# Field-interaction tower: the sums over products taken two units at a time instead of four

### Which function is being tuned?

```python
# e: [1024, 32, 64], gathered from 32 tables by ids
p, q = e[:, ROW_IDX], e[:, COL_IDX]            # 496 pairs i < j
z = jnp.einsum('bne,hne,bnh->bn', p, kernel, q)
h = jnp.concatenate([z, dense_ctx], axis=1)    # 512 columns
h = jnp.maximum(h @ W_top1 + b_top1, 0.0)
h = jnp.maximum(h @ W_top2 + b_top2, 0.0)
y = h @ W_top3
```

### What does the change do?

`BATCH_UNITS` goes from 4 to 2: `reduce_batch` runs 24 times a chunk instead of 12, each time for two units (4 matmuls of the program, 8 records), three units after the second of them. The slots of the product ring are freed, and waited for, in twos; the ring has 7 slots instead of 8. `HEAD_AT` counts in batches, so its factor is changed so that the pieces of the network stay behind the same units. The bank of `z_ps` is still copied after 32 and 48 summed units (`GROUP_BATCHES` is now 16).

```diff
-BIL_RING, PROD_RING, ROWS_RING, IN_RING = 3, 8, 3, 4
-BATCH_UNITS = 4
+BIL_RING, PROD_RING, ROWS_RING, IN_RING = 3, 7, 3, 4
+BATCH_UNITS = 2
 BATCHES = NS // BATCH_UNITS
 GROUP_BATCHES = 32 // BATCH_UNITS
 REDUCE_LAG = 3
...
-HEAD_AT = {reduce_unit((q + 1) * BATCHES + i + 1): (q, i) for q in range(CHUNKS - 1) for i in range(len(PIECES))}
+HEAD_AT = {reduce_unit((q + 1) * BATCHES + 2 * i + 3): (q, i) for q in range(CHUNKS - 1) for i in range(len(PIECES))}
```

### What does the profiler show before the change?

The page is one execution under the profiler, slowest core; times in us unless marked ns, Lnnn a source line. Parts: engine busy times, 40 slices in busy tenths (PEclk is TensorE's granted clock), DMA queues, the critical chain, the costliest instruction groups (busy, mean ns, idle before and its releaser), DMA issues.

```text
span 468.4 us, 9503 instructions
## 1 busy us (share of the span) xinstructions
PE 405.4 (87%) x3168; PEld 241.4 (52%) x3168; DVE 326.0 (70%) x354; ACT 265.6 (57%) x2085; POOL 241.9 (52%) x260
## 2 busy tenths in 40 slices
PE   0224899999979999999979999999979999999976
PEld 0113445455545556555545556555545656555555
DVE  1113588899977565799977565799977565799920
ACT  1000486659835655659835654659835654659841
POOL 5777777777777777777777777774000000000000
PEclk9999799999999999999999999999999999999999
DMA  5777871111111111111111111110000000000000
GB/s 127 166 167 165 191 209 27 29 28 25 30 27 29 28 27 29 27 27 30 26 29 29 26 29 28 26 29 18 2 1 2 2 1 1 1 1 3 1 1 0
DMA packets 13633, 19.28 MB, mean 41 GB/s; under 512 B 5584, under 2 KB 6928, under 8 KB 13584
## 3 DMA queue, kind: packets, MB, share of 16 engines
q1 hardware_dynamic: 5392, 10.27, 9.3%
q0 software_dynamic: 8192, 8.40, 9.0%
HBM read 18.65 MB, written 0.00 MB: 40 GB/s over the span
## 4 chain that ended last, share of the span: by engine, by line
PE 71%; DVE 11%; issue 9%; POOL 6%; DMA 2%; ACT 1%; DVEq 0%
PE bil L489 31%; PE z_ps L509 19%; PE bil L474 10%; POOL gathered L325 6%; PE side_ps L533 5%; DVE prod L418 4%; PE side_ps L538 2%; DVE prod L425 2%; DVE rows_prod L409 2%; PE bil L533 2%; DMA gathered<-in_tbl,ids_sb 1%; DVE inner L427 1%; DVE inner L429 1%; PE bil L538 1%; PE z_ps L523 1%
## 5 line engine op out<-in xcount | busy, mean ns | idle before, releaser
L343 ACT ACTIVATE rows_prod<-rows_prod 128x64 f32<-128x64 f32 x1024 | 245.1, 241 | 130.6 <-DVE rows_prod L409 130.4
L325 POOL DMA_INDIRECT gathered<-in_tbl,ids_sb x256 | 241.7, 944 | 80.4 <-issue 77.7
L418 DVE TENSOR_TENSOR prod<-bil,emb 128x1024 f32<-128x1024 f32 x160 | 190.2, 1216 | 58.0 <-PE bil L489 58.0
L489 PE MATMUL bil<-emb,k_sb 64*128 64x256 f32 x1536 | 201.1, 396 | 15.5 <-DVE emb L397 8.5
L343 ACT ACTIVATION_READ_ACCUMULATOR rows_prod<-rows_prod 128x1 f32 x1024 | 191.7, 187 | 0.0
L489 PEld LDWEIGHTS bil<-emb,k_sb 64*128 64x128 f32 x1536 | 143.7, 191 | 92.5 <-DVE prod L418 30.1
L509 PE MATMUL z_ps<-prod,sel_sb 128*32 128x512 f32 x704 | 92.3, 598 | 1.6 <-DVE prod L418 1.6
L409 DVE TENSOR_TENSOR rows_prod<-bil,gathered 128x1024 f32<-128x1024 f32 x64 | 77.6, 1213 | 22.8 <-PE bil L474 22.8
L474 PE MATMUL bil<-k_sb,emb 64*128 64x512 f32 x256 | 69.8, 623 | 3.3 <-DVE prod L418 3.3
L457 PE MATMUL bil<-ident_sb,gathered 64*128 64x64 f32 x256 | 14.8, 238 | 37.9 <-DMA gathered<-in_tbl,ids_sb 36.2
L509 PEld LDWEIGHTS z_ps<-prod,sel_sb 128*32 128x32 f32 x704 | 19.9, 109 | 48.3 <-issue 44.3
(11 more groups left out here) (25 smaller groups left out, 69.2 us busy)
## 6 DMA issues: line engine op xcount, KB each, us to landing
k_sb<-in_k_blocks SPq DMA_DIRECT2D x24, 256.0 KB, 4.9
gathered<-in_tbl,ids_sb POOLq DMA_INDIRECT x256, 2.5
k_sb<-in_k_blocks SPq DMA_DIRECT2D x8, 192.0 KB, 5.7
inner<-in_dense_rows SPq DMA_DIRECT2D x64, 1.0 KB
w_sb<-in_w SPq DMA_DIRECT2D x1, 1024.0 KB
k_sb<-in_k_blocks SPq DMA_DIRECT2D x8, 64.0 KB, 3.7
w_sb<-in_w SPq DMA_DIRECT2D x1, 512.0 KB
ids_sb<-in_ids SPq DMA_DIRECT2D x1, 128.0 KB, 2.1
```

The lines of the kernel that those rows point to most:

```text
L325: pool.indirect_dma_start(gathered[:, q % 2, t, field * EMBED:(field + 1) * EMBED], None, tables[field], bass.IndirectOffsetOnAxis(ap=ids_ ...
L343: last = act.activation(row, row, ACT.Copy, accum_out=z_rows[:, t, half, col + x:col + x + 1])
L418: dve.tensor_tensor(out, x_y[:, :, :], both.to_broadcast([P, 2, BANK]), ALU.mult)\
L489: last = pe.matmul(out[:, s, i * CHUNK:(i + 1) * CHUNK], k_sb[rows, n, :], e[rows, j, :], start=True, stop=True)
```

### What were the times without the change?

| | |
|---|---|
| time, median of 3 (lowest to highest) | 472.85 us (470.19 to 473.06) |
| the profiled execution: its time, its span | 470.26 us, 468.4 us |
| TensorE matmuls: busy, share | 405.4 us, 87%, 3168 instructions |
| VectorE: busy, share | 326.0 us, 70% |
| ScalarE: busy, share | 265.6 us, 57% |
| granted TensorE clock, mean of the span | 0.993 |
| bilinear matmuls of fields and inner units (L489) | x1536, 201.1 us |
| bilinear matmuls of batch units (L474) | x256, 69.8 us |
| selector matmuls (L509), from the product ring | x704, 92.3 us |
| selector matmuls (L509), from `inner` | x64, 28.5 us |

### What did the forecast say?

TensorE was taken to bound the kernel; about 12 us for added passages, less 7 us of waits for VectorE and 1 us at the end, made 4 us more, so 476.5 us, range 468 to 484.

### What happened to the run time?

The edit saved 3.4% of the run time.

The changed kernel takes 455.69 us (median of 4, 455.12 to 457.14) where the kernel before takes 472.96 us beside it (470.19 to 475.04): ratio 0.966, 95% interval 0.963 to 0.969. It is 17 us faster; 476.5 us had been forecast, with a range of 468 to 484. The two profiled executions took 470.26 and 456.08 us, so the traces hold 14.2 of these 17 us.

A forecast was written before the change was run, and what follows sets the result against it.

The forecast's parts named there:

- TensorE bounds the kernel: Where the change acts, TensorE was said to be the bound, busy for 87% of the span, with VectorE second at 70%.
- passages between the two kinds of matmul: On TensorE around each burst of sums: 0.17 + 0.08 = about 0.25 us, so 48 further bursts cost about 12 us.
- The ring of seven slots: Product ring: 7 slots said to be no tighter than 8, since slots come free in twos; no time charged.
- The end: After the last product: TensorE's 1.59 us wait would now take in the first two of four summed units, about 0.9 us saved.
- what can come back: TensorE's waits for VectorE to empty bilinear buffers: some 10 us lost, of which about 6 to 8 us should go.
- VectorE's backlog would be spread more evenly: At the bilinear buffers: shorter bursts spread the backlog, helping remove about 6 to 8 us of TensorE's waits.
- The strongest way to the other side: Four-unit bursts cause most waits for VectorE: some 14 us back, passages 8 us, near 466 us; faster by over 1%: 0.16.

### Why was the prediction wrong?

**The main cause.** Between the units, whose bilinear products TensorE makes and VectorE takes away, TensorE does the selector sums in bursts. For a burst it needs no buffer that VectorE has yet to empty, and the change spreads the bursts evenly, every 2 or 3 units instead of every 5 or 6. Undoing this spacing alone in the changed kernel (pairs of short bursts one unit apart; the ring, their number and length left as changed) brought the time from 455.7 back to 472.6 us. An undisturbed chunk, a quarter of the batch in 64 units, went from 101.83 back to 105.48 us, where it was 105.33 before the change. (Some 3 of these 17 us, as an estimate, go to two stretches of low clock that the profile of that kernel shows and that of the changed kernel does not.) That the sums then also come later is not the cause: with all bursts put off by two units but evenly spaced the kernel took 461.3 us.

How it works is read from both engines. In mid-run TensorE makes a unit every 0.89 us; VectorE takes about 1.14 us for its product (2.35 us for two), more for an inner unit. In a long run of units the three buffers fill and TensorE stops; in the sums that follow VectorE empties them and stops in its turn. The timeline of VectorE in the kernel before shows its stops (in brackets, us); TensorE's bursts there ended at 220.59, 227.10 and 235.87 us, and each stop ends 1.2 us after one:

```profile
221.77 2.36 DVE L418 TENSOR_TENSOR prod<-bil,emb 128x1024 f32<-128x1024 f32 x2 [0.42 <-PE bil L489]
...
228.28 1.23 DVE L418 TENSOR_TENSOR prod<-bil,emb 128x1024 f32<-128x1024 f32 x1 [0.76 <-PE bil L489]
...
237.06 2.35 DVE L418 TENSOR_TENSOR prod<-bil,emb 128x1024 f32<-128x1024 f32 x2 [1.29 <-PE bil L489]
```

In the same part of the changed kernel they are more, but short:

```profile
218.25 1.23 DVE L409 TENSOR_TENSOR rows_prod<-bil,gathered 128x1024 f32<-128x1024 f32 x1 [0.56 <-PE bil L474]
...
222.04 1.23 DVE L418 TENSOR_TENSOR prod<-bil,emb 128x1024 f32<-128x1024 f32 x1 [0.30 <-PE bil L489]
...
225.82 1.23 DVE L418 TENSOR_TENSOR prod<-bil,emb 128x1024 f32<-128x1024 f32 x1 [0.29 <-PE bil L489]
...
230.34 2.36 DVE L418 TENSOR_TENSOR prod<-bil,emb 128x1024 f32<-128x1024 f32 x2 [0.44 <-PE bil L489]
```

That VectorE's speed is the other half of it was shown by leaving out half of its fields products, in both kernels: the advantage of two units at a time fell from 3.5 us a chunk to -0.55 us.

**What was right.**

- TensorE bounds the kernel, and passages between the two kinds of matmul cost it time. 48 more bursts had been priced at 12 us, 0.25 us each. With half of the fields products left out, so that VectorE holds TensorE up less, 12 more a chunk cost 2.7 us, so an estimate for the four chunks is 4 x 2.7 = 11 us. That the size came out so near is partly luck: some 0.10 us of the 0.25 was waiting, as told below, and the 0.14 us by which two short bursts are longer than one long one had been left out.
- The ring of seven slots is no tighter: the kernel before with that ring took 472.3 us, ratio 1.002.
- The end: from the last bilinear matmuls to the turning it was 450.73 - 445.40 = 5.33 us, now 436.57 - 432.09 = 4.48, so 0.85 us saved where 0.9 had been said.

**The step that failed** is the term "what can come back", sized at some 10 us in which TensorE waits for VectorE, of which 6 to 8 would go. The third chunk became 3.5 us shorter although its passages cost 2.7 us more, so about 6.2 us of waits went from it. The four chunks together became 14.1 us shorter and paid some 11 us; without the 0.85 us at the end, about 24 us of waits went, as an estimate, where 7 had stood in the sum. (The sum also had a slip: 4 us more than 472.85 are 476.85, not 476.5.) That VectorE's backlog would be spread more evenly was named, with the right sign, but put down to shorter bursts, where it was their spacing. The size was off by more than three times, for these reasons.

- It was sized from one row of waits, that of the weight loads of fields units (30.1 us), of which a third to a half was taken as lost. Weight loads run beside matmuls (busy for 241 and 405 us of a span of 468), and their rows do not measure the loss: all rows of weight loads that wait for VectorE fell only from 70 to 67 us. The matmuls' own waits for VectorE, which had not been counted, fell from 21 to 8 us; the largest of them, 8.5 us before and 5.1 after, is for embeddings that VectorE copies and not for an emptied buffer. More was hidden. In a chunk of the kernel before, 5.62 us were open idle time, and a further 3.1 us lay in units and transposes that held the engine longer than in the same kernel with half of the fields products left out (64.64 against 61.53 us).
- One of the hidden waits was booked as a passage. The unit ahead of a burst held TensorE 1.06 us against 0.89 in mid-run, and these 0.17 us were priced as a passage; in the changed kernel such a unit mostly holds it 0.96 us. So some 0.10 of the 0.17 us was waiting.
- The other side was not looked at. VectorE waited 58.0 + 22.8 us for bilinear products, in stops that follow the bursts; its timeline would have shown that the two engines stop in turn. That these rows then shrank by 16.1 us adds no evidence of its own: VectorE's work is the same and the span 14.1 us shorter, so its idle time has to shrink by about as much.

**The strongest way to the other side** had been given as 466 us, for the case that the long bursts cause most of the waits. That rival was the nearest, and still too small. Its wording was not quite right either: the kernel before with its long bursts cut in two halves one unit apart took 476.5 us. It was the long runs of units between the sums that cost, not the length of a burst.

The Trainium skill, "Perfetto Trace Analysis", section "Optimization Strategy", says that the same gap repeating on the engine that should be saturated can mean too little SBUF or PSUM for the next tile. The trace of the kernel before agrees in part: a wait of 0.58 us for a buffer that VectorE has to empty recurs at the same place of each of the first three chunks, and three buffers of two banks are what TensorE can run ahead by. The longest one that recurs so, of 2.55 us, is for embeddings and not for a buffer. More buffers weren't tried; evenly spaced work got most of it without them.

**Left open.** Long bursts split with three units between their halves took 466.2 us, and the evenly spaced sums put off by two units 461.3 us, not 455.7. Some 3 us of both are low clock at the ends of two chunks; what the rest is (the halves left close together in two places of a chunk, later sums) wasn't separated. The 3 us by which the medians differ more than the profiled executions are in no trace either. Most executions of the kernel before recorded a mean granted clock of 0.982 to 0.989, the profiled one 0.993, so low clock may be part of it.

### What carries over to other kernels?

Where a producer engine runs ahead of its consumer through a few buffers, and also has work that doesn't need them, spread that work evenly and finely, even at a price for each burst: here about 0.23 us was paid for each of 48 further bursts, and about 24 us of waits went. Before pricing such a change, read the waits in both directions, and compare how long the same group holds the engine in disturbed and undisturbed places: a wait of a tenth or two of a microsecond shows as a longer group, not as idle time. Splitting without spacing paid the price here and got nothing.

### What did the runs show of the hardware?

TensorE's clock fell at the ends of some chunks in several of the experiments, though not in the profiled executions of the kernel before and of the changed one. In the kernel with long bursts split three units apart it fell after TensorE had waited 1.95 us for VectorE's copy of the embeddings (windows of TensorE: length, busy us and instructions, granted clock, DMA share, GB/s):

```profile
340.00:342.00 2.00, 0.40 (x9) 1.00 0.00 0
342.00:344.00 2.00, 1.66 (x18) 0.90 0.00 0
344.00:346.00 2.00, 2.00 (x12) 0.50 0.00 0
346.00:348.00 2.00, 2.00 (x16) 0.75 0.00 0
```

A burst of two units that began at 345.45 us held the engine 1.75 us instead of 1.00. 0.50 is 1.2 GHz of 2.4. The kernel before has a longer wait at the same place, 2.55 us, and there the clock stayed at 1.00, so the wait by itself doesn't decide it. The Trainium skill, "TensorE: Matmul & The Clock Gate", section "What's actually happening", says that the window in which the gate judges activity runs freely and doesn't start anew with the kernel. That would fit such differences, but no run here shows it. Such a stretch cost a chunk about 1.6 us (104.96 us for the third chunk of that kernel against 103.34 for its second, whose clock was 1.00), so variants of one kernel are better compared by a chunk at full clock than by their whole time.
